# Attention in chunks of 512 queries instead of 256, with the value products grouped and the next head's row maxima shifted

**Profiler page.** One profiled execution on the slowest core, in us unless ns is written; L12 is line 12 of the kernel. 1 busy time (PEld: TensorE's weight loads), 2 busy tenths in 40 slices (PEclk: granted clock), 3 DMA queues, 4 the chain that ended last, 5 costly groups with the idle time before them and its releaser, 6 DMA issues. The chain is left out here.

```text
span 4798.8 us, 91217 instructions
## 1 busy us (share of the span) xinstructions
PE 3935.3 (82%) x28184; PEld 3250.4 (68%) x28184; DVE 2834.7 (59%) x5429; ACT 1719.7 (36%) x2801; POOL 1439.8 (30%) x1696
## 2 busy tenths in 40 slices
PE   4888557479989899898998989999669996896281
PEld 3777432357767677676776777777469995895271
DVE  4898645367767577675776767754443335444164
ACT  3777423003333333333333333344343332331151
POOL 0333100004434344343443433455123332000415
PEclk8999879559999999999999999999789998997596
DMA  2322037410010200101001010000031111452364
GB/s 80 114 99 107 36 108 254 95 43 0 0 44 0 44 0 0 44 0 44 0 0 44 0 43 1 0 1 0 2 100 52 57 53 53 160 182 100 121 204 123
DMA packets 160757, 289.11 MB, mean 60 GB/s; under 512 B 45813, under 2 KB 141767, under 8 KB 150868
## 3 DMA queue, kind: packets, MB, share of 16 engines
q1 hardware_dynamic: 149776, 257.00, 17.5%
q0 software_dynamic: 10864, 30.67, 2.0%
HBM read 214.91 MB, written 72.97 MB: 60 GB/s over the span
## 5 line engine op out<-in xcount | busy, mean ns | idle before, releaser
L1038 ACT ACTIVATE at_P<-at_S 128x512 f32<-128x512 f32 x1352 | 807.9, 598 | 1469.5 <-PE at_S L1072 1375.4
L944 DVE TENSOR_REDUCE at_part<-at_T 128x512 f32 (+1 forms) x1352 | 918.0, 686 | 573.2 <-PE at_T L1058 572.4
L932 POOL TENSOR_TENSOR at_even<-at_even,at_P 128x256 f32<-128x256 f32 x1144 | 887.2, 776 | 1105.8 <-ACT at_P L1038 1098.0
L1072 PE MATMUL at_S<-at_Qhi,at_Khi 98*128 (+1 forms) x2704 | 850.7, 315 | 35.3 <-ACT at_P L1038 18.9
L959 DVE TENSOR_TENSOR at_odd<-at_odd,at_P 128x256 f32<-128x256 f32 x1144 | 656.7, 574 | 208.4 <-ACT at_P L1038 207.0
L1072 PE MATMUL at_S<-at_Qhi,at_Klo 98*128 (+1 forms) x2704 | 766.9, 284 | 0.0
L1072 PE MATMUL at_S<-at_Qlo,at_Khi 98*128 (+1 forms) x2704 | 765.9, 283 | 0.0
L1081 PE MATMUL at_U<-at_P,at_V 128*64 128x256 f32 x5408 | 744.4, 395 | 0.0
L1058 PE MATMUL at_T<-at_Khi,at_Qhi 98*128 (+1 forms) x2704 | 606.4, 316 | 136.4 <-DMA at_Qlo<-qr 111.7
L1072 PEld LDWEIGHTS at_S<-at_Qhi,at_Khi 98*128 98x128 f32 x2704 | 515.9, 191 | 240.1 <-issue 190.9
L1058 PEld LDWEIGHTS at_T<-at_Khi,at_Qhi 98*128 98x128 f32 x2704 | 451.2, 207 | 213.8 <-issue 105.4
(11 more groups left out here) (299 smaller groups left out, 7074.5 us busy)
## 6 DMA issues: line engine op xcount, KB each, us to landing
ga_adj<-in_adj_dram SPq DMA_DIRECT2D x26, 1664.0 KB, 6.8
ca_adj<-in_adjT_dram SPq DMA_DIRECT2D x26, 1664.0 KB
ed_rows<-combine SPq DMA_DIRECT2D x52, 512.0 KB, 3.6
es_w<-in_L_ffn_W_dram SPq DMA_DIRECT2D x64, 256.0 KB
qc<-lu_hilo SPq DMA_DIRECT2D x32, 416.0 KB, 3.1
kc<-lu_hilo SPq DMA_DIRECT2D x32, 416.0 KB, 3.2
slots_in<-rt_zero POOLq DMA_DIRECT2D x11, 768.0 KB, 14.0
es_x<-slots_in SPq DMA_DIRECT2D x32, 264.0 KB
```

Source lines behind the costliest of these rows:

```text
L932: pool.tensor_tensor(even[:, :], even[:, :], half, ALU.add).then_inc(even_sum, 1)
L944: dve.tensor_reduce(part[:, at, 2 * j:2 * j + 2].rearrange("p a t -> p (a t)"), Tp[slot2(j)][:, :, :], AX.X, ALU.max).then_inc(top_part, 1)
L1038: act.activation(Pr[slotp(j)][:, :, :], Sp[slot2(j)][:, :, :], ACT.Exp, scale=SCALE).then_inc(expd, 1)
L1072: done = pe.matmul(Sp[slot2(j)][:, half, :], x[b][:, k], y[b][:, cols], start=(n == 0), stop=(n == 2))
```

**Old kernel.**

| | before |
|---|---|
| time, median of 3 | 4800.22 us |
| span of the profiled execution | 4798.8 us |
| TensorE (PE) busy | 3935.3 us, 82% |
| weight load (PEld) busy | 3250.4 us, 68% |
| VectorE (DVE) busy | 2834.7 us, 59% |
| ScalarE (ACT) busy | 1719.7 us, 36% |
| GpSimd (POOL) busy | 1439.8 us, 30% |

**Reference program.**

```python
def _L0_ffn_ref(hidden_states, ...):
    NUM_HEADS, UP_HEAD, ROPE_HEAD = 8, 64, 32
    ...
    q = jnp.concatenate([q_c, _rope(q_r)], axis=-1)
    k = jnp.concatenate([k_c, jnp.broadcast_to(_rope(k_r), (b, NUM_HEADS, s, ROPE_HEAD))], axis=-1)
    scale = 1.0 / jnp.sqrt(jnp.float32(UP_HEAD + ROPE_HEAD))
    attn = jax.nn.softmax(jnp.einsum('bhqd,bhkd->bhqk', q, k) * scale, axis=-1)
    o = jnp.einsum('bhqk,bhkd->bhqd', attn, v).transpose(0, 2, 1, 3).reshape(b, s, NUM_HEADS * UP_HEAD)
    x = o @ w_o + residual
    ...
```

**Change tried.** A head is now one chunk of 256 queries (`short`, 13 steps of 256 keys) and six chunks of 512 queries (26 steps of 128 keys each): `second`, four `mid` ones and `last`. A wide step makes three score products of 512 columns instead of six of 256, one exponential over 128x512 as before, and one value product of 512 columns. The maxima of the next head are products of 512 columns too, in two buffers, and begin in the first step of `second` instead of step 4 of the first chunk; they are spread as the lists in `MAXES` say. The value products are issued in groups of four (once six) wide steps. The sums of exponentials are 512 wide: GpSimd adds the even steps and VectorE the odd ones. The loads of a head are split in high parts (needed for maxima) and low parts, high ones first; and the loads of the first head are issued ahead of some constants. The denominators have a PSUM bank of their own, from which VectorE takes their reciprocal.

```diff
-PRE_MID = [1] * STEPS
-PRE_FIRST = [0, 0, 0, 0, 2, 2, 2, 2, 1, 1, 1, 1, 1]
-PRE_LAST = [2, 2, 2, 2, 2, 2, 1, 0, 0, 0, 0, 0, 0]
-SLOTS_P = 6
+WIDE = 512
+CHUNKS = NP // WIDE + 1
+TAIL = T // 2
+HSTEPS = (CHUNKS - 1) * T + TAIL
...
+BEHIND = 8
...
+MAXES = {"short": (0, [0] * 13), "second": (0, [1, 2] * 13), "mid": (39, [1] * 26), "last": (143, [2] * 8 + [1] * 10 + [0] * 8)}
+SHORT_AT, WIDE_AT = {3: 0, 7: 4, 12: 8}, {3: 0, 7: 4, 11: 8, 15: 12, 19: 16, 25: 20}
+SLOTS_S, SLOTS_P = 3, 10
 AHEAD = 3
-TURN = 8
+TURN = 19
...
-        Sp = [st.ps(f"at_S{n}", [P, 2, CQ]) for n in range(3)]
-        Tp = [st.ps(f"at_T{n}", [P, 2, CQ]) for n in range(3)]
-        Up = st.ps("at_U", [P, 512])[:, 0:CQ + 2]
+        Sp = [st.ps(f"at_S{n}", [P, WIDE]) for n in range(SLOTS_S)]
+        Tp = [st.ps(f"at_T{n}", [P, WIDE]) for n in range(2)]
+        Up = st.ps("at_U", [P, WIDE])
         RO = st.ps("at_RO", [P, 2, D])
+        sums_ps = st.ps("at_sums", [P, WIDE])
...
             def top_row(h, b):
                 sp.wait_ge(top_kept, h + 1)
                 sp.dma_start(Qhi[b][QD:QD + 1, :]..., toprow[:, :]...).then_inc(top_in[b], 16)
...
         @block.tensor
...
+            def scores(kind, g, b, c, j):
+                pe.wait_ge(expd, g + (j + 3 - before_s(kind, j)))
+                products = ((Khi, Qhi), (Klo, Qhi), (Khi, Qlo))
+                to = Sp[slot_s(kind, j)]
...
+                    for n, (x, y) in enumerate(products):
+                        done = pe.matmul(to[:, :], x[b][:, j * P:(j + 1) * P], y[b][:, from_q(c)], start=(n == 0), stop=(n == 2))
                 done.then_inc(scored, 1)
...
+            def values(kind, g, h, b, c, first, end):
+
+                if first == 0:
+                    pe.wait_ge(u_kept, h * CHUNKS + (c + 1))
+                for j in range(first, end + 1):
+                    pe.wait_ge(expd, g + (j + 3))
...
+                        half = j % 2
+                        done = pe.matmul(Up[half * UP:(half + 1) * UP, :], V[b][:, j, :], Pr[slot_p(kind, j)][:, :],
+                                         start=(j < 2), stop=(j >= T - 2))
+                    done.then_inc(valued, 1)
...
+            def chunk(kind, h, b, c, final):
+                base, planned = maxes(kind, c)
+                g = first_step(h, c)
...
+                for j in range(length(c)):
                     ahead = j + AHEAD
...
+                    if ahead < length(c):
+                        scores(kind, g, b, c, ahead)
+                    elif kind != "last":
+                        scores("second" if kind == "short" else "mid", g + length(c), b, c + 1, ahead - length(c))
+                    if kind == "second" and not final and j == 0:
+
+                        pe.wait_ge(hi_loaded[1 - b], (h + 1 - (1 - b)) * (4 * 8) + 4 * 16)
+                    if not final:
...
+                        for n, kc, tile in planned[j]:
+                            top_step(base + n, kind == "second" and n == 0, 1 - b, kc, tile, (MAXES[kind][0] + n) % 2)
+                    if kind == "last" and not final and j == TURN:
                         top_turn(h + 1)
...
+                    group = SHORT_AT if kind == "short" else WIDE_AT
+                    if j in group:
...
+                        values(kind, g, h, b, c, group[j], j)
+                if kind == "last":
+                    if not final:
+                        pe.wait_ge(lo_loaded[1 - b], (h + 1 - (1 - b)) * (3 * 8) + 3 * 16)
+                        pe.wait_ge(top_in[1 - b], (h + 1 - (1 - b)) * 8 + 16)
+                        for j in range(AHEAD):
+                            scores("short", g + T, 1 - b, 0, j)
...
+                    sums(h, c)
+                    out(h, c, 0)
+                    out(h, c, 1)
```

More of the change, by code:

```diff
@@ L800, in attend @@
     SCALE = float(1.0 / np.sqrt(np.float32(QD)))
-    kq_loaded = [core.sem(f"at_kq_loaded{b}") for b in range(2)]
+    hi_loaded = [core.sem(f"at_hi_loaded{b}") for b in range(2)]
+    lo_loaded = [core.sem(f"at_lo_loaded{b}") for b in range(2)]
     v_loaded = [core.sem(f"at_v_loaded{b}") for b in range(2)]
@@ L828, in attend @@
         wo = st.sb("at_wo", [P, HEADS, D])
[L829 to L834, removed]
+        Pr = [st.sb(f"at_P{n}", [P, WIDE]) for n in range(SLOTS_P)]
+        even = st.sb("at_even", [P, WIDE])
+        odd = st.sb("at_odd", [P, WIDE])
+        both = st.sb("at_both", [P, WIDE])
@@ L842, in attend, with slot_s @@
+        Tp = [st.ps(f"at_T{n}", [P, WIDE]) for n in range(2)]
+        Up = st.ps("at_U", [P, WIDE])
         RO = st.ps("at_RO", [P, 2, D])
+        sums_ps = st.ps("at_sums", [P, WIDE])
         block = st.block()
[L847 to L860, removed]
+        def slot_s(kind, j):
+            return (j + 2) % 3 if kind == "short" else j % 3
@@ new lines, in before_s, with slot_p, before_p @@
+        def before_s(kind, j):
+            return 2 if kind in ("mid", "last") and j < 2 else 3
+        def slot_p(kind, j):
+            if kind == "short":
+                return (j + 3) % 8
+            return j % 8 if j < 24 else j - 16
+        def before_p(kind, j):
+            if kind == "short":
+                return (7, 1, 19 + j) if j < 5 else (8, 1, 11 + j) if j < 8 else (8, 0, j - 8)
+            if j >= 24:
+                return (T + TAIL, 2, j) if kind == "second" else (T, 1, j)
+            if j >= 8:
+                return 8, 0, j - 8
+            return (8, 1, 5 + j) if kind == "second" else (10, 1, 16 + j)
@@ new lines, in is_short, with length, first_step, first_even @@
+        def is_short(c):
+            return isinstance(c, int) and c == 0
+        def length(c):
+            return TAIL if is_short(c) else T
+        def first_step(h, c):
+            return h * HSTEPS + (0 if is_short(c) else c * T - (T - TAIL))
+        def first_even(h, c):
+            return h * EVENS + START + (0 if is_short(c) else c * TAIL - (TAIL - (TAIL + 1) // 2))
+        def first_odd(h, c):
+            return h * ODDS + START + (0 if is_short(c) else c * TAIL - (TAIL - TAIL // 2))
@@ new lines, in evens, with odds, outs, tiles @@
+        def evens(j):
+            return max(j // 2 + 1, 2)
+        def odds(j):
+            return max((j + 1) // 2, 2)
+        def outs(h, c, r):
+            return h * TAIL + (r if is_short(c) else c * 2 + (r - 1))
+        def tiles(h, c, q):
+            return h * T + (q if is_short(c) else c * 4 + (q - 2))
+        def maxes(kind, c):
+            base, counts = MAXES[kind]
+            if kind == "second":
+                made = [(0, n) for n in range(T)] + [(CHUNKS - 1, n) for n in range(TAIL)]
+            elif kind == "short":
+                made = []
+            else:
+                made = [(c - 1, n) for n in range(T)]
+            at, out = 0, []
+            for count in counts:
+                out.append([(at + n,) + made[at + n] for n in range(count)])
+                at += count
+            assert at == len(made)
+            return base if kind != "mid" else c * T + (base - 2 * T), out
@@ L862, in program, with head @@
+        def program(chunk, heads):
+            def head(h, b, final):
+                chunk("short", h, b, 0, final)
+                chunk("second", h, b, 1, final)
+                with heads.Fori(2, CHUNKS - 1) as c:
+                    chunk("mid", h, b, c, final)
+                chunk("last", h, b, CHUNKS - 1, final)
             with heads.Fori(0, HEADS // 2 - 1) as i:
@@ L921, in _ @@
         def _(pool):
[L922 to L932, removed]
@@ L934, in _ @@
-            pool.sem_inc(even_sum, 4)
-            program(chunk, lambda h, b: None, pool)
+            def chunk(kind, h, b, c, final):
+                g = first_step(h, c)
+                made = first_even(h, c)
+                for j in range(2, length(c), 2):
+                    pool.wait_ge(expd, g + (j + 3))
+                    if j == 2:
+                        pool.wait_ge(both_sum, h * CHUNKS + (c + 1))
+                        pool.tensor_tensor(even[:, :], Pr[slot_p(kind, 0)][:, :], Pr[slot_p(kind, 2)][:, :], ALU.add).then_inc(even_sum, 2)
+                    else:
+                        pool.wait_ge(even_sum, made + evens(j - 2))
+                        pool.tensor_tensor(even[:, :], even[:, :], Pr[slot_p(kind, j)][:, :], ALU.add).then_inc(even_sum, 1)
@@ L947, in top_end, with odd_step @@
             def top_end(h):
-                dve.wait_ge(top_part, (h + 1) * HSTEPS + 2)
+                dve.wait_ge(top_part, (h + 1) * HSTEPS + (TOPS + 2))
                 dve.tensor_reduce(top[:, :], part[:, :, :].rearrange("p c t -> p t c"), AX.X, ALU.max, negate=True).then_inc(top_done, 1)
[L951 to L954, removed]
+            def odd_step(kind, g, made, n, j):
+                dve.wait_ge(expd, g + (j + 3))
+                if j == 3:
@@ L955, in odd_step @@
                     dve.wait_ge(both_sum, n + 1)
[L956 to L1001, removed]
```

(164 more changed lines are left out.)

141 lines of the change are left out of this document (64 added, 77 removed).

**Outcome.** Faster: a run takes 3.5% less time than it did.

The changed kernel took 4632.17 us (median of four runs, 4627.94 to 4638.64) beside 4801.05 us for the kernel before on the same chip: a ratio of 0.965, 95% interval 0.9638 to 0.9661. It is 169 us faster; 286 had been forecast, and the range ended at 4600.

What follows compares the result with a forecast made beforehand. TensorE was taken to bound the attention, 199.7 of 200 us busy. Gains of 70 (wide products), 108 (groups) and 90 (head's start) less 20 (VectorE), about 250, plus some 35, gave 4515 us, range 4430 to 4600.

Steps and rivals of the forecast that it cites:

- Fewer groups of value products: TensorE's value products in attention: at least 0.26 us fixed cost a group, 728 groups becoming 312, gaining 108 us.
- the lead-in to each group: TensorE ahead of each value group: together with the lower clock behind each stall, some 35 us more gain.
- Wide fp32r products: Score and maxima products on TensorE: about 13 ns each is not streaming; half of 10816 vanish, gaining 70 us.
- The head's start: TensorE's wait of up to 13.8 us for the next head's load goes in seven heads, gaining about 90 us.
- the VectorE term: Where two maxima fall in a step TensorE waits for VectorE: some 3 us a head, 20 us lost in all.
- The rival outcome: VectorE's burst deficit, 1.3 us at each of 312 groups, takes 405 us back: about 4935 us; slower had 0.04.

**Why the prediction was wrong in size and right in direction.**

The change makes attention work on chunks of 512 queries instead of 256, issues the value products in fewer groups, and begins the next head's row maxima a chunk later. It was forecast to bring 4800 us down to 4515, at best 4430 and at worst 4600. It took 4632 us: the direction was right, the gain 169 us instead of 286, and the time outside the range. The gain has three parts, each shown by undoing it alone, and against them stands a loss to VectorE that was priced far too low.

**Fewer groups of value products: right as a mechanism.** The forecast had at least 0.26 us of fixed cost a group, 728 groups becoming 312, so 108 us, and some 35 more that it laid to the lead-in to each group and to the lower clock behind stalls. With twelve groups in a wide chunk instead of six the kernel took 4704.3 us, 72 us more for 288 groups: 0.25 us each over the whole, 0.35 in a steady chunk with maxima (42.55 us for 40.4) and 0.30 in the last head's, without (36.0 for 34.2). Scaled to 416 groups, that is 104 to 146 us. It is the largest part of the gain. The cost sits where TensorE goes from the score and maxima products to the value products and back: some 0.09 us ahead of a group, 0.15 us within it, and 0.10 behind it. It is the same for 256 columns and for 512. Both the type (fp32r to float32) and the shape of the weights (128 to 64 columns) change there; no run tells the two apart.

**Wide fp32r products: mis-sized.** The forecast read 0.12 us from start to start, took off 0.107 us of streaming, called the other 13 ns the fixed cost of a product, and claimed 70 us for half of the 10816 products (4992 went, which makes 65). With every wide product cut in two the kernel took 4673.3 us, only 41 us more, of which the chunks account for 34: 7 ns for each product saved. A wide product starts about 0.234 us after the one before it, where streaming at 2.4 GHz is 0.213. By the starts, most of what isn't streaming grows with the columns; by the run, about half of the 13 ns was no fixed cost. The Trainium skill, page "TensorE: Matmul & The Clock Gate", section "Wait — 56ns, not 53.3ns?", puts the fixed part at about 2.5 ns a product; by it, an estimate, the 4992 products would have been worth 12 us. The trace agrees that the fixed part is below 13 ns, but not on the figure: 7 ns were measured.

**The head's start: right in kind, smaller in size.** The forecast was 90 us, 13 us in each of seven heads, for TensorE no longer waiting for the next head's keys and queries. With that wait alone put back, the kernel took 4703.5 us, 71 us more. Five heads grew by 11 to 16 us, and the two at which the loop over pairs of heads branches back by 1.1 and 0.3 us. In those two TensorE stands for another reason: the short chunk (the first 256 queries) takes 36.6 and 35.5 us instead of 21.9, TensorE waits for nothing that the profile shows, and the instruction queues of the DMA carry packets in a stretch that the data fill to 98%. With the loads of keys, queries and values cut to one tile, these chunks fell to 28.0 us each and the kernel to 4609.4 us. The load of data thus makes 8 us of that stall, and 6 stay with the branch. That the stall is the fetch of instructions is the reading that fits; the fetch itself was not timed. The trace of the kernel before had it already: in each of the same two heads TensorE stood twice, up to 9.5 us put down to ScalarE's exponentials and up to 7.0 us at "issue", and no wait for the load is recorded. So the forecast counted as waits for the load two heads that stood on the branch back, and for them the change gained next to nothing.

**VectorE: the step with the largest miss.** The forecast knew that TensorE would wait for the maxima where two fall in one step, and put that at 3 us a head, 20 us in all. The waits of the products came out so: 23.4 us in 45 waits. Their price did not. With reductions of 288 ns instead of 686, and all else the same, the heads took 74.5 us less, 10.6 us on average in each of the seven that make maxima for the next. It comes from all three kinds of wide chunk: the steady ones fell from 40.4 to 39.9 us (14 us in all), the first of a head from 46.4 to 48.4 us to about 43.6 to 44 (23 us), and the last from 41.6 to 44.7 us to 38.3 (34 us); the short chunks gave the other 4. The larger part has nothing to do with the clock. A head that ran at a granted clock of 1.00 throughout took 271.4 us, and 263.6 with the quick reduction; seven times these 7.9 us would be 55 us (an estimate). In the kernel as changed the weight loads of the maxima products waited for reductions another 85.7 us, up to 1.3 us at a time, and 18.7 us with the quick ones. The forecast counted the products' own waits alone. How much of a weight load's wait is lost was not measured by itself. The smaller part is the clock. Behind the waits at the start of the last chunk, the granted clock fell to 0.5, 1.2 GHz, for some 6 us in three heads, and the row of maxima was kept 3.1 us later (37.7 us instead of 34.6); one head lost 1.6 us that way. With the quick reduction this drop was gone at that place in every head. The Trainium skill, same page, section "A second HAM failure mode: psum-queue depth-cycling" (HAM is its name for the block that grants the clock), tells of a kernel in which "the PE micro-idles between MM groups frequently enough that HAM oscillates"; this trace agrees, with 2.10 us busy of 3 and then a clock of 0.50.

**The main cause of the outcome.** The kernel got faster because it pays for 416 fewer value groups (104 to 146 us), no longer waits for the load in five heads (71 us) and has 4992 fewer fp32r products (41 us): 216 to 258 us. It got faster by only 169 because TensorE now loses time to VectorE's reductions, and the quick reduction puts that loss at 74.5 us. If the parts add up, 141 to 183 us should be left, and 169 lies between. Against the forecast the VectorE term is short by 54 us, the wide products by 29, the head's start by 19, and the groups by up to 39. The 74.5 us count as a loss of the change only as far as the kernel before did not pay them. No run gave that kernel the quick reduction; but its trace shows no product waiting for a reduction in the heads, weight loads waiting 0.4 us at most, and between the starts of two heads TensorE busy 249.71 of 250 us at a clock of 1.00. So by the trace most of the loss is new. The rival outcome, that VectorE's deficit in the runs between groups would take back 405 us, did not come: a chunk with one maximum a step loses only 0.5 us to the reductions, and the wide add took 0.77 us where 1.1 had been assumed.

**What to carry to other kernels.**

Going from fp32r score products to float32 value products and back cost TensorE 0.25 to 0.35 us here whatever the width, so issue such work in as few and as long groups as the buffers allow. Don't take "time per product less streaming" for a fixed cost from one width: read it at two widths, or halve one, first. When a wait is taken away, look in the trace whether every stage that you count really waits for it: two of seven did not here. When work for another engine is bunched (two reductions a step), count the weight loads that wait for it beside the products, and the clock that is lost behind.

**What the runs showed of the hardware.**

- fp32r products of 256 columns started 0.12 us apart and those of 512 columns 0.234 us, at a granted clock of 1.00; cutting one in two cost 7 ns.
- Each more group of float32 value products between fp32r score products cost 0.35 us in a chunk with maxima and 0.30 us in one without.
- Waits for VectorE of up to 0.8 us were followed by a granted clock of 0.50 for some 6 us, in some heads and not in others of the same program; with reductions of 288 ns instead of 686 there was none at that place.
- Where the outer loop branches back, TensorE stood 8.4 us at "issue" while the data transfers filled the DMA; with nearly no transfers it stood 2.4 us, and the chunk still took 6 us more than its fellows. With each wide product cut in two, so with more instructions, and with the same transfers, it took 41.2 us instead of 36.6 and 35.5.
